# Recurrence stage: the projection and silu of z at states 6 to 8, the output and residual at state 2

## The diff under test

On TensorE `project_z(c)` goes from states 14 and 15 to 6 and 7, and `output(c - 1)` from state 6 to 2. On ScalarE `keep_z` goes from state 14 to 6 and `gate` from 15 to 8, right behind `keep_u`, whose own table preload is removed. On VectorE `residual` goes from state 7 to 2, and the load of the residual's rows is issued at state 13 of the chunk itself. Waits follow the new users of `work`.

```diff
 # sync
-                if n == 0 and c > 0:
-                    load_x(c - 1)
+                if n == 13:
+                    load_x(c)
...
-            load_x(STEPS - 1)
 # tensor: hidden(k)
-                if k >= 2:
-                    pe.wait_ge(sz_ready, k - 1)
 # output(c, before)
-                    pe.wait_ge(xc_ready, D * (before + 1))
-                else:
-                    pe.wait_ge(sz_ready, c + 1)
+                    pe.wait_ge(h_relu, before + 1)
 # turn(k)
+                if k >= 2:
+                    pe.wait_ge(o_used, k - 1)
 # project_z(c, d)
-                        pe.wait_ge(bc_part, PARTS * (c + 2))
+                        pe.wait_ge(xc_ready, D * (c + 2))
 # low_rank(k)
-                if k >= 2:
-                    pe.wait_ge(o_used, k - 1)
+                if k >= 1:
+                    pe.wait_ge(sz_ready, k)
 # tensor, loop over the states
+                if n == 2 and c > 0:
+                    output(c - 1, k if k < STEPS else None)
+                if k < STEPS:
                     if n == 3:
                         turn(k)
                     if n in (4, 5):
                         project_x(k, n - 4)
-                if n == 6 and c > 0:
-                    output(c - 1, k if k < STEPS else None)
+                if n in (6, 7):
+                    project_z(c, n - 6)
...
-                if n in (14, 15):
-                    project_z(c, n - 14)
 # scalar: keep_u(k)
                 act.activation(u, conv[k % 2][:, :, :], ACT.Silu).then_inc(u_ready, 1)
-                act.preload_act_table_set(EXP_LN)
 # scalar, loop over the states
                     if n == 8:
                         keep_u(k)
+                if n == 6:
+                    keep_z(c)
+                if n == 8:
+                    gate(c)
...
-                if n == 14:
-                    keep_z(c)
-                if n == 15:
-                    gate(c)
 # vector, loop over the states
+                if n == 2 and c > 0:
+                    residual(c - 1)
                 if n == 7 and c > 0:
-                    residual(c - 1)
                     moments_x(c - 1)
```

## What the kernel has to compute

```python
h = relu(adj @ x @ gcn_w + gcn_b);  h = layernorm(h) * ln_g + ln_b
xz = h @ w_in;  xc, z = xz[:, :256], xz[:, 256:]
u = silu(causal_conv(xc, 4 taps) + conv_b)
dbc = u @ w_xp                                 # 8 columns for dt, 16 for B, 16 for C
dt = softplus(dbc[:, :8] @ w_dt + b_dt)
state = exp(dt * A) * state + dt * B * u       # scan over the 4096 nodes, 16 states
y = (state . C + u * D_skip) * silu(z)
x = layernorm(x + y @ w_out)
```

## The kernel as it stood

| what | value |
|---|---|
| time, median of 3 runs | 1585.38 us (1584.19 to 1587.15) |
| the profiled execution | 1589.44 us, its span 1587.9 us |
| TensorE (PE) busy | 1355.5 us, 85% of the span |
| VectorE (DVE) busy | 1129.9 us, 71% |
| ScalarE (ACT) busy | 987.1 us, 62% |
| GpSimd (POOL) busy | 503.2 us, 32% |
| the scan, L1706 | 256 times, mean 1272 ns |
| the product with B, L1652 | 128 times, mean 1198 ns |

### Profiler output for the unedited kernel

How to read it: one execution, slowest core, us unless ns; L and a number is a source line. 1 busy time by engine, 2 the same in 40 slices (tenths; PEclk the granted TensorE clock), 3 DMA queues, 4 the chain that set the end, 5 groups by cost and what they waited for, 6 DMA issues and landing times. The chain is left out here.

```text
span 1587.9 us, 25652 instructions
## 1 busy us (share of the span) xinstructions
PE 1355.5 (85%) x8532; PEld 911.6 (57%) x8532; DVE 1129.9 (71%) x2153; ACT 987.1 (62%) x1665; POOL 503.2 (32%) x437
## 2 busy tenths in 40 slices
PE   4899999588998898999776399957999993899996
PEld 4688788233434343443322155536788883788885
DVE  5766576459989898998999422238676665777876
ACT  5787786257675766767664200017887864888873
POOL 1011000228797877879877112110000000000000
PEclk8999999789999999999999699978999996999998
DMA  9999900202222212222222355521001001112121
GB/s 123 113 116 118 110 20 27 77 28 67 72 69 60 85 54 82 68 66 75 66 81 83 107 163 165 166 75 54 20 20 40 20 26 55 47 42 57 33 60 34
DMA packets 157314, 112.87 MB, mean 71 GB/s; under 512 B 8089, under 2 KB 136129, under 8 KB 157249
## 3 DMA queue, kind: packets, MB, share of 16 engines
q1 hardware_dynamic: 122336, 89.03, 19.7%
q0 software_dynamic: 34864, 23.07, 13.9%
q10 hardware_dynamic: 48, 0.02, 0.0%
HBM read 134.87 MB, written 10.78 MB: 92 GB/s over the span
## 5 line engine op out<-in xcount | busy, mean ns | idle before, releaser
L1706 DVE TENSOR_TENSOR_SCAN mamba_X<-mamba_dA,mamba_state,mamba_X 128x512 f32<-128x512 f32 x256 | 317.0, 1272 | 22.9 <-ACT mamba_dA L1522 18.8
L1191 POOL TENSOR_TENSOR mamba_X<-mamba_X,mamba_C 128x1024 f32<-128x1024 f32 x128 | 301.6, 2356 | 23.4 <-DMA mamba_C<-scratch_dt 6.5
L1328 PE MATMUL mamba_y<-mamba_X,kept_ident 128*128 128x512 f32 x512 | 252.8, 617 | 21.3 <-DVE mamba_sz L1658 12.5
L479 PE MATMUL gat_bank<-gat_G,gat_m 128*128 128x259 f16 x2048 | 234.8, 278 | 23.1 <-DVE gat_G L752 15.4
L479 PE MATMUL mix_bank<-mix_G,mix_m 128*128 128x256 f16 x2048 | 228.0, 275 | 29.0 <-DVE mix_G L752 25.8
L479 PE MATMUL spread_bank<-spread_G,spread_m 128*128 128x260 f16 x2048 | 232.0, 276 | 19.3 <-DVE spread_G L752 15.9
L479 PEld LDWEIGHTS gat_bank<-gat_G,gat_m 128*128 128x128 fp8e4 x2048 | 201.4, 99 | 56.4 <-issue 20.6
L479 PEld LDWEIGHTS mix_bank<-mix_G,mix_m 128*128 128x128 fp8e4 x2048 | 201.3, 99 | 55.6 <-issue 27.6
L479 PEld LDWEIGHTS spread_bank<-spread_G,spread_m 128*128 128x128 fp8e4 x2048 | 199.3, 98 | 51.8 <-issue 16.1
L1522 ACT ACTIVATE mamba_dA<-mamba_dt,mamba_A 128x512 f32<-128x512 f32 x256 | 170.0, 682 | 87.2 <-DVE mamba_X L1706 86.1
L513 ACT ACTIVATE mix_m<-mix_s_now,last_s 128x512 int8<-128x512 f32 x256 | 161.2, 711 | 30.1 <-PE mix_bank L479 15.3
(11 more groups left out here) (322 smaller groups left out, 1568.5 us busy)
## 6 DMA issues: line engine op xcount, KB each, us to landing
mamba_C<-scratch_dt SPq DMA_DIRECT2D x128, 256.0 KB, 3.2
gcn_stage<-kept_adj SPq DMA_DIRECT2D x64, 256.0 KB, 2.7
kept_adj<-in_adjT POOLq DMA_DIRECT2D x7, 2048.0 KB, 43.9
spread_xt<-scratch_x SPq DMA_DIRECT2D x12, 256.0 KB, 3.8
mix_xt<-scratch_feat SPq DMA_DIRECT2D x12, 256.0 KB, 4.7
kept_adj<-in_xT SPq DMA_DIRECT2D x4, 512.0 KB, 6.4
kept_adj<-in_adjT POOLq DMA_DIRECT2D x4, 512.0 KB, 14.3
gat_xt<-in_x SPq DMA_DIRECT2D x8, 256.0 KB, 9.6
```

The source lines that it names most:

```text
L479: mm = pe.matmul(bank[2 * b + k][:, 0:part_width(k, wide)], mask, Gw[k][:, GROUP * g + t, :], start=(g == 0 and t == 0), stop=(g == GROUPS ...
L1191: pool.tensor_tensor(x, x, per_tile(C[m % CRING][:, :]), ALU.mult).then_inc(hC_ready, 1)
L1328: mm = pe.matmul(ps_y[:, d, :], ident[:, :], X[m % XRING][:, d, :], start=(n == 0), stop=(n == STATE - 1))
L1706: dve.tensor_tensor_scan(x[:, d, :], dA[:, i % ARING, :], x[:, d, :], state[:, n, d:d + 1], ALU.mult, ALU.add).then_inc(scanned, 1)
```

## Timing with the edit

Change in run time: +1.8%.

The changed kernel takes 1613.3 us (median of 4 runs, 1612.59 to 1614.58), the kernel before 1584.8 us beside it. The ratio is 1.0181 (95% interval 1.0163 to 1.0199): it is slower, by 1.8%. The profiled execution after took 1614.58 us, 25.1 us more than that of before.

What follows compares the result with a forecast made beforehand. The prediction took VectorE to bound the recurrence stage. Chunk losses of 22 us (five with a gather), 3 us each (last two) and 1 us (first) made 29 us, less some 2 us for shrinking waits: 1612 us, range 1600 to 1620.

Steps and rivals of the forecast that it cites:

- VectorE sets the time: Recurrence stage: sixteen states per chunk, each two scans and a product, follow each other on VectorE with little idle.
- they free nothing: State 15: two ScalarE table loads per chunk, 1.283 us each, disappear where VectorE does not wait, so no gain.
- VectorE would wait 4.8 us for the output: State 2, before the residual: VectorE stands still some 4.8 us; about 4.1 us remain after absorbing the B wait.
- the 22 us forecast: Five chunks with a gather, each forecast to lose 4.4 us, together 22 us.
- The last two chunks: Chunks with nothing to gather, forecast to lose 3 us each.
- The first chunk: The chunk without output, forecast to lose 1 us.
- 27 forecast: Whole kernel: chunk losses of 29 us, less some 2 us for other waits that shrink.
- The silu of z at state 8: Two halves of 0.630 us ahead of awaited decays; tap chain's 1 us head start leaves 0.3 us.
- The rival forecast of 1576 us: ScalarE time saved at state 15 starts following chunk's preparation earlier, removing 14.9 us of ScalarE waits; chance of faster 0.07.

## Afterwards

### Why the time came out as forecast, and which terms were off

The main cause is the residual's new place. At state 2 VectorE waits for the output of the previous chunk, which TensorE makes only after the gating product has released it and after the sum, the skip and the gather that stand in front: 25.8 us of standing still in seven chunks, none of it in the kernel before. With only the z part (projection and silu of z) undone, these waits stayed and the kernel still took 1607.4 us against 1587.8 us; with output and residual undone and z kept early, it took 1591.8 us. Measured alone, the residual's part is thus worth 19.6 us and the early z 4.0 of the 28.5 us. With the output alone put ahead of the sum, the skip and the gather, the wait in front of the residual fell from 28.0 to 2.9 us and the time to 1601.5 us.

- The forecast that VectorE sets the time held: the two table loads less per chunk took 18.1 us of work from ScalarE, and the time rose. That they free nothing, as VectorE would not wait for ScalarE at state 15, did not hold in full. VectorE's waits for du (the input that GpSimd makes for a chunk's products) shrank from 13.8 to 10.8 us. They were 15.1 us with the z part alone put back, and 10.4 to 11.8 us in every kernel that keeps z early. So the z part does this; whether by the loads that went or by the earlier silu, no run separates.
- On the table loads the Trainium skill (ScalarE: Activation LUTs, What ACT_TABLE_LOAD costs) gives 1283 ns for the load and about 1380 ns for a drain with it, 2.66 us per switch. The traces agree with the first, 1283 ns in every group; the drain does not show here. In the changed kernel a silu ends at 528.91 + 0.58 = 529.49, the load starts at 529.50 and the next decay at 530.80, so a load is worth 1.3 us, and the measurement decides.
- The forecast that VectorE would wait 4.8 us for the output in every chunk with a gather was read from one chunk of before, in which the first sum took 3.44 us. This is the term that was mis-sized: the waits were 4.73, 4.58, 3.03, 3.04 and 3.04 us, 18.4 us instead of 24. In the three short ones TensorE ran the same sum in 1.98 us, in the two long ones in 3.68 and 3.53 us. These five chunks became 13.8 us longer (3.37, 3.86, 1.30, 2.79 and 2.45, from the first product of a chunk to that of the next), not the 22 us forecast.
- The last two chunks, forecast at 3 us each, became 6.55 and 2.02 us longer, 8.6 in all. In the first of them nothing waited for ScalarE at state 10 before; now there are 2.83 us there and 5.24 us in front of the residual. The first chunk, forecast at 1 us, grew by 1.46 us.
- The terms measured add up to 23.8 us, against 27 forecast. The time of the profiled executions differs by 25.1 us, 1.0 us of it ahead of the first product, where the change touches nothing. The medians differ by 28.5 us, since the profiled run of before lies above its median. The total came out within 2 us of the forecast; that it came so close is in part luck, as errors of its terms cancelled and the medians lie further apart than the traced executions.
- The silu of z at state 8 was forecast to cost little, 0.3 us per chunk, since the stall at state 2 gives the convolution taps a head start. As a net over the stretch that step held: from the product for state 4 to the second scan of state 10, which waits for its decay, it is 28.1 us now (503.42 to 531.52) and was 28.4 us (698.35 to 726.73). Those 28.4 us, however, held the residual's 0.7 us, which are no longer there, so like for like the stretch grew by about 0.4 us. The wait itself grew by more, from 1.70 to 2.88 us in the chunk shown, into the room that the residual and two short waits left, 0.19 and 0.31 us in the kernel before. That the silu delays the decays was shown by taking it ahead of that of u: 1604.2 us, with the waits for the decays down from 27.7 to 19.6 us.
- The rival forecast of 1576 us, in which ScalarE's free time at state 15 starts the next chunk's preparation earlier, did not come about: its gain shows at most in the 3.0 us less of waits for du, and the waits for the decays of ScalarE, which it wanted gone, rose by 8.9 us to 27.7. In the program that preparation stands at fixed states and waits for VectorE and TensorE; that this is what held it back was not tried.

### What to carry to other kernels

When a step is moved earlier in the program of the engine that sets the time, ask first when its input is made: count what stands in front of the producer in its own engine's program, from the event that releases it. A saving on another engine need not pay: here 18.1 us less work on ScalarE took 3.0 us off one wait, and what was merged to save it put 8.9 us onto another. Of two pieces that share a table, try first the order in which the one whose input is ready goes first; here that gave 8.1 us of waiting back. A stall that is removed by reordering can come back in part at the next wait: of the 25.1 us of waiting that went when the output was put ahead, the trace shows 11.8 us kept.

### What the runs showed of the hardware that had not been expected

After the same idle time of 1.95 us in front of the first sum, TensorE ran that sum at different clocks in different chunks of one execution. The windows of the changed kernel over these matmuls (us, busy, granted clock, DMA share, GB/s):

```profile
492.45:495.81 3.36, 3.36 (x4) 0.53 0.26 78
564.37:566.19 1.82, 1.82 (x5) 1.00 0.52 132
776.10:782.70 6.60, 6.60 (x8) 0.53 0.15 48
```

A granted clock of 0.53 is close to the lower of the two levels, 1.2 of 2.4 GHz; 1.00 is the upper. TensorE had been busy 2.17 us of the 4.45 us ahead of the first window and 2.09 us of the 4.37 us ahead of the second, so this share does not tell them apart. The third window, in the chunk without a gather, holds sum and skip, 6.60 us where the last chunk took 3.54 us for the same two at a granted clock of 1.00 (846.56 to 850.10), and stands ahead of the longest wait of all, 5.24 us. The Trainium skill (TensorE: Matmul & The Clock Gate, Part 1) calls the number of slow matmuls at the start of a kernel variable from run to run. No run here shows that; what this trace shows is a variation between chunks of one execution, 3.53 against 1.98 us for the same sum. What decided it in each chunk was not tried.
